# The gates' low-rank products as one fp32r product for each two tiles

### What is the reference?

```python
    def _L0_ffn_ref(x, W, Wp, bp, sim, temp, Wd0, Wu0, ...):
        base = jnp.einsum('bcd,od->bco', x, W)
        ...
        lw = jax.nn.softmax(logits, axis=1)
        top1 = jnp.argmax(lw, axis=1)
        ret = jnp.where(jnp.arange(E)[None, :] == top1[:, None], lw, 0.0)
        ...
        l = jnp.stack([jnp.einsum('bcr,or->bco', jnp.einsum('bcd,rd->bcr', x, d), u) for d, u in zip(downs, ups)], axis=2)
        res = jnp.sum(ret[..., None] * l, axis=2)
        return base + res
    x = L0_attn_x
    x = x + _layernorm(_L0_attn_ref(_layernorm(x, axis=-1), ...), axis=-1)
    x = x + _layernorm(_L0_ffn_ref(_layernorm(x, axis=-1), ...), axis=-1)
```

### What was edited?

A tile's lane grows to 64 columns: the gates rounded to fp32r twice, then what rounding left of them, then zeros. The up-weights stand beside them as rounded, remainder, rounded. The product is then fp32r over all 128 rows, one instruction for each two tiles, with the same `wu_z` for both halves. The gates now take two turns (two tiles each), one copy of twice the width, and three VectorE instructions in place of one, the last after a wait and placed behind `mean`. The up-weights are split once in the set-up.

```diff
-        wu_raw, wu_z = sb("wu_raw", [P, PT, LANE]), sb("wu_z", [P, PT, E])
+        wu_raw, wu_z, wu_spare = sb("wu_raw", [P, 2, 2, LANE]), sb("wu_z", [P, 2, E], F32R), sb("wu_spare", [P, E], F32R)
...
-        gated, gated_t = sb("gated", [P, PT, LANE]), sb("gated_t", [P, P])
+        gate, gated, gated_t = sb("gate", [P, PT, RANK]), sb("gated", [P, PT, 2 * LANE], F32R), sb("gated_t", [P, 2, P], F32R)
...
             def gated_copy(n):
                 act.wait_ge(dt_done, n + 1)
-                act.activation(gated_t[:, :], ps_d[:, 0:P], ACT.Copy).then_inc(dt_out, 1)
+                act.activation(gated_t[:, :, :].rearrange("p k c -> p (k c)"), ps_d[:, 0:2 * P], ACT.Copy).then_inc(dt_out, 1)
...
             def gates(n):
                 dve.wait_ge(route_link, n * 9 + 9)
-                dve.tensor_tensor(gated[:, :, 0:RANK], picked[:, :, :], rank_wide(total), ALU.mult).then_inc(gated_ready, 1)
+                dve.tensor_tensor(gate[:, :, :], picked[:, :, :], rank_wide(total), ALU.mult)
+                up = gated[:, :, :].rearrange("p t (s l) -> p t s l", s=2)[:, :, :, 0:RANK]
+                dve.tensor_tensor(up, picked[:, :, :].unsqueeze(2).to_broadcast([P, PT, 2, RANK]),
+                                  total[:, :].unsqueeze(2).unsqueeze(3).to_broadcast([P, PT, 2, RANK]), ALU.mult).then_inc(gate_up, 1)
+
+            def gates_low(n):
+                dve.wait_ge(gate_up, n + 1)
+                dve.tensor_tensor(gated[:, :, RANK:2 * RANK], gate[:, :, :], gated[:, :, 0:RANK].bitcast(F32), ALU.subtract).then_inc(gated_ready, 1)
...
                 elif part == 2:
                     dve.wait_ge(post_mm, 2)
-                    for t in range(PT):
-                        rr = slice(LANE * t, LANE * (t + 1))
-                        last = dve.tensor_copy(wu_z[rr, t, :], ps_z0[rr, 0:E])
+                    link(dve.tensor_copy(wu_spare[:, :], ps_z0[:, 0:E]), post_link)
+                    for t in range(2):
+                        up, low = slice(2 * LANE * t, 2 * LANE * t + LANE), slice(2 * LANE * t + LANE, 2 * LANE * (t + 1))
+                        dve.tensor_copy(wu_z[up, t, :], wu_spare[up, :].bitcast(F32))
+                        last = dve.tensor_tensor(wu_z[low, t, :], ps_z0[low, 0:E], wu_spare[low, :].bitcast(F32), ALU.subtract)
                     last.then_inc(post_dve, 1)
...
                 if has(a + 3):
                     mean(a + 3)
+                if done:
+                    gates_low(a - 2)
+                if has(a + 3):
                     variance(a + 3)
...
             def turn_gated(n, bank_free):
                 pe.wait_ge(gated_ready, n + 1)
                 pe.wait_ge(*bank_free)
-                pe.transpose(ps_d[:, 0:P], gated[:, :, :].rearrange("p t c -> p (t c)"), ident[:, :]).then_inc(dt_done, 1)
+                for k in range(2):
+                    last = pe.transpose(ps_d[:, k * P:(k + 1) * P],
+                                        gated[:, 2 * k:2 * k + 2, :].rearrange("p t c -> p (t c)").bitcast(F32), ident[:, :])
+                last.then_inc(dt_done, 1)
 
             def low_rank(n):
                 pe.wait_ge(dt_out, n + 1)
                 for k in range(2):
-                    r = slice(2 * k * LANE, 2 * (k + 1) * LANE)
-                    pe.matmul(ps_z[k][:, :, RW:ZW], gated_t[r, :], wu_z[r, 2 * k:2 * k + 2, :],
+                    pe.matmul(ps_z[k][:, :, RW:ZW], gated_t[:, k, :], wu_z[:, :, :],
                               start=False, stop=True, skip_group_check=True).then_inc(z_done, 1)
```

More of the change, by code:

```diff
@@ L158, in layer @@
             sem("route_link"), sem("logits_ready"), sem("exps_ready"), sem("gated_ready"))
+        gate_up = sem("gate_up")
         dt_done, dt_out, z_done, varz, eps_z, rstdz = (
@@ L217, in _ @@
             pool.memset(y_all[:, :, E:VW], (EPS * E) ** 0.5).then_inc(pool_consts, 1)
-            pool.memset(wu_raw[:, :, :], 0.0)
-            pool.memset(gated[:, :, :], 0.0)
-            pool.memset(wu_z[:, :, :], 0.0).then_inc(pool_consts, 1)
+            pool.memset(wu_raw[:, :, :, :], 0.0)
+            pool.memset(gated[:, :, :].bitcast(F32), 0.0)
+            pool.memset(wu_z[:, :, :].bitcast(F32), 0.0).then_inc(pool_consts, 1)
             pool.wait_ge(pool_consts, 5)
@@ L662, in later_weights @@
                     link(dve.tensor_tensor(sim_sq[:, :], sim_raw[:, :], sim_raw[:, :], ALU.mult), post_link)
-                    dve.tensor_copy(wu_raw[:, :, 0:RANK],
-                                    ffn_raw[:, E:E + RANK].unsqueeze(1).to_broadcast([P, PT, RANK])).then_inc(post_dve, 1)
+                    dve.tensor_copy(wu_raw[:, :, 0, 0:2 * RANK].rearrange("p t (s l) -> p t s l", s=2),
+                                    ffn_raw[:, E:E + RANK].unsqueeze(1).unsqueeze(2).to_broadcast([P, 2, 2, RANK]))
+                    dve.tensor_copy(wu_raw[:, :, 1, 0:RANK],
+                                    ffn_raw[:, E:E + RANK].unsqueeze(1).to_broadcast([P, 2, RANK])).then_inc(post_dve, 1)
                 elif part == 1:
@@ L1018, in later_weights @@
                     pe.wait_ge(post_dve, 2)
-                    pe.matmul(ps_z0[:, 0:E], wu_raw[:, :, :].rearrange("p t c -> p (t c)"), centre[:, :],
+                    pe.matmul(ps_z0[:, 0:E], wu_raw[:, :, :, :].rearrange("p t s c -> p (t s c)"), centre[:, :],
                               start=True, stop=True).then_inc(post_mm, 1)
```

### Where does the old version spend its time?

How to read it: one execution, slowest core, us unless ns; L and a number is a source line. 1 busy time by engine, 2 the same in 40 slices (tenths; PEclk the granted TensorE clock), 3 DMA queues, 4 the chain that set the end, 5 groups by cost and what they waited for, 6 DMA issues and landing times.

```text
span 157.3 us, 3061 instructions
## 1 busy us (share of the span) xinstructions
PE 132.0 (84%) x882; PEld 107.2 (68%) x882; DVE 130.2 (83%) x552; ACT 111.1 (71%) x372; POOL 85.0 (54%) x143
## 2 busy tenths in 40 slices
PE   0989589999899999999999999999999699157040
PEld 1567468887798788879878987888798488036010
DVE  6888879997979999999899987998888897844602
ACT  3566468969796997899699969997994795240130
POOL 5322527607475958686677758784665424524211
PEclk9999999999999999999999999999999999955555
DMA  4622420000000002000200020010001001001001
GB/s 101 198 80 86 116 67 6 0 0 0 6 0 2 0 0 71 0 0 2 71 2 0 2 69 0 0 67 6 0 2 67 4 0 67 0 0 67 2 0 67
DMA packets 5266, 4.83 MB, mean 31 GB/s; under 512 B 594, under 2 KB 5250, under 8 KB 5250
## 3 DMA queue, kind: packets, MB, share of 16 engines
q1 hardware_dynamic: 5104, 4.51, 9.2%
q10 hardware_dynamic: 146, 0.13, 0.3%
HBM read 2.54 MB, written 2.10 MB: 29 GB/s over the span
## 4 chain that ended last, share of the span: by engine, by line
PE 70%; DVE 13%; ACT 7%; POOL 4%; issue 2%; DMA 2%; POOLq 1%; DVEq 0%; ACTq 0%
PE ps_s L950 10%; PE ps_a L970 8%; PE ps_z L991 7%; PE ps_b L970 5%; PE ps_c L970 5%; PE ps_a L960 4%; PE ps_z L1004 4%; PE ps_b L960 3%; PE ps_s L981 2%; PE ps_c L960 2%; PE ps_s L939 2%; PE ps_d L927 2%; PE ps_d L929 2%; PE ps_d L928 2%; PE ps_b L920 2%
## 5 line engine op out<-in xcount | busy, mean ns | idle before, releaser
L355 ACT ACTIVATE probs<-ps_s,neg_max 128x256 f32<-128x256 f32 x64 | 27.1, 488 | 10.6 <-DVE neg_max L535 10.5
L535 DVE TENSOR_REDUCE neg_max<-ps_s 128x2 f32<-128x512 f32 x32 | 21.7, 682 | 1.1 <-PE ps_s L950 1.1
L950 PE MATMUL ps_s<-qk_t 64*128 64x256 f32 x128 | 18.1, 402 | 1.0 <-ACT probs L355 1.0
L970 PE MATMUL ps_a<-v_all,probs_t 128*128 128x129 f32 x128 | 17.6, 280 | 0.0
L970 PEld LDWEIGHTS ps_a<-v_all,probs_t 128*128 128x128 f32 x128 | 15.6, 191 | 2.3 <-issue 2.3
L991 PE MATMUL ps_z<-w_z,x_t 128*128 128x190 f32 x64 | 13.9, 352 | 2.2 <-DVE x_all L650 2.2
L650 DVE SCALAR_TENSOR_TENSOR x_all<-ps_z,rsz,x_all 128x128 f32<-128x128 f32 x32 | 9.4, 346 | 7.6 <-POOL rsz L263 7.6
L253 POOL TENSOR_TENSOR inv_norm<-norm,power 128x4 f32<-128x4 f32 x8 | 8.1, 1016 | 13.7 <-DVE norm L604 13.7
L950 PEld LDWEIGHTS ps_s<-qk_t 64*128 64x128 f32 x128 | 11.1, 186 | 6.1 <-issue 5.3
L555 DVE SCALAR_TENSOR_TENSOR x_all<-y_all,rsy,x_all 128x128 f32<-128x128 f32 x32 | 14.2, 463 | 1.1 <-POOL rsy L257 1.1
L257 POOL TENSOR_TENSOR rsy<-var_y,power 128x4 f32<-128x4 f32 x8 | 8.5, 1061 | 10.5 <-ACT sq_y L366 10.5
(11 more groups left out here) (255 smaller groups left out, 410.9 us busy)
## 6 DMA issues: line engine op xcount, KB each, us to landing
x_all<-x SPq DMA_DIRECT2D x7, 256.0 KB, 2.7
out<-x_all SPq DMA_DIRECT2D x7, 256.0 KB, 2.1
x_all<-x SPq DMA_DIRECT2D x2, 128.0 KB, 2.8
out<-x_all SPq DMA_DIRECT2D x2, 128.0 KB, 1.7
w_raw<-w_attn ACTq DMA_DIRECT2D x1, 128.0 KB, 2.8
w_raw<-w_attn SPq DMA_DIRECT2D x1, 128.0 KB, 2.9
bo_bp<-vectors SPq DMA_DIRECT2D x1, 80.0 KB, 3.5
ffn_raw<-w_ffn SPq DMA_DIRECT2D x1, 71.5 KB
```

Source lines behind the costliest of these rows:

```text
L355: last = act.activation(probs[:, u, j, :], ps_s[u % 2][:, j * T:(j + 1) * T], ACT.Exp, bias=neg_max[:, u, j:j + 1])
L535: dve.tensor_reduce(neg_max[:, u, :], ps_s[u % 2][:, :].rearrange("p (j k) -> p j k", j=TILES), AX.X, ALU.max, negate=True).then_inc(max_r ...
L950: last = pe.matmul(ps_s[h][:, j * T:(j + 1) * T], qk_t[r, b, 0, j * P:(j + 1) * P], qk_t[r, b, 1, :], start=True, stop=True)
L970: last = pe.matmul(unit_bank[u][:, j * VW:(j + 1) * VW], probs_t[:, u, i, j * P:(j + 1) * P], v_all[:, at:at + VW], start=(i == 0), stop=( ...
```

### How long did it take before?

| what | value |
|---|---|
| median of 3 runs | 158.54 us (158.47 to 159.1) |
| the profiled execution's own time | 159.12 us |
| its span | 157.3 us |
| TensorE busy | 132.0 us (84%) |
| VectorE busy | 130.2 us (83%) |
| ScalarE busy | 111.1 us (71%) |
| GpSimd busy | 85.0 us (54%) |
| chain that ended last, by engine | PE 70%, DVE 13%, ACT 7%, POOL 4% |
| TensorE, low-rank product (L1004), in that chain | 4.0% of the span |
| ScalarE copy of 128x512 out of PSUM (L361), mean | 605 ns |

### What happened to the run time?

About level: a run takes 0.27% less time than it did.

| kernel | median | runs |
|---|---|---|
| before | 159.03 us (157.77 to 159.39) | 20 |
| changed | 158.59 us (158.24 to 158.79) | 20 |

The ratio is 0.9973, 95% interval 0.9962 to 0.9983: 0.43 us faster (0.27% of 159.03). The profiled runs stand 0.69 us apart (159.12 and 158.43 us), somewhat more than the medians.

What follows compares the result with a forecast made beforehand. TensorE was taken to set the pace in passes 2 to 7, VectorE close behind. Gains of 0.1 us in passes 2 to 4, 0.2 each in 5 to 7, zero in drained passes: 0.7 us less, 157.9 us, range 156.8 to 159.2.

Steps and rivals of the forecast that it cites:

- the half per cent called likeliest: Whole kernel: a time within 0.5% of the old one, chance 0.44, against 0.40 for faster and 0.16 for slower.
- In passes 2 to 4 that uses up its 0.5 us of idle time, so the period can't shrink by more than 0.05 us: Passes 2 to 4: VectorE's added gates work, 0.45 us, fills its idle time; 0.1 us gained in all.
- The outcome that the forecast named as the way to the slower side: Passes 2 to 4 lose 0.3 us each, drained passes 0.2 us each, nothing gained elsewhere: 159.8 us; slower had chance 0.16.
- The weights' set-up costs VectorE little, off the path: Set-up: the added VectorE work on the weights was taken as small and off the path, with no size given.
- The product frees about 0.38 us of TensorE, 0.27 net of the second turn: TensorE, each full pass: product from 0.63 to 0.25 us, second turn of the gates adds about 0.11 us.
- 0.2 us each in passes 5, 6 and 7: Passes 5 to 7, where TensorE was taken to set the pace: each 0.2 us shorter.
- The drained passes come out at zero: Two drained passes: product saves about 0.75 us; VectorE 0.45, second turn 0.2 and wider copy 0.1 us cancel it.

### Why was the forecast near in time and wrong in how it got there?

The forecast was 157.9 us: 0.7 us gained on a starting time of 158.54, which is 157.84. Measured was a gain of 0.43 us, from 159.03 to 158.59, in the forecast direction and within the half per cent called likeliest. The nearness is luck: one stretch lost 0.9 us against the forecast, and gains elsewhere, most of it one that the sum didn't hold, made up for it.

In the profiled runs the changed kernel is 0.57 us ahead before the first gate is worked out, loses 0.79 us in passes 2 to 4, gains 0.94 in passes 5 to 7 and is even in the two drained passes, 8 and 9, in which no attention is left.

**The main cause.** The changed kernel gains because of its set-up, hardly because of its loop. With only extra VectorE work of the kind in the new set-up added to the old kernel, the time fell by 0.46 us (ratio 0.9967, 0.9954 to 0.9979), as much as the whole change brought (0.9973, 0.9962 to 0.9983). The loop's cheaper product and its later gates nearly cancel. With the two extra VectorE instructions of the gates and their wait left out of the changed kernel it took 156.87 us, 2.1 us under the old one; with VectorE's part of the loop alone added to the old kernel it took 161.50 us, 2.55 us above it. In passes 2 to 4 the two instructions push VectorE through a second stall beside GpSimd, and a pass takes 0.26 us more than in the old kernel in spite of the cheaper product. With GpSimd's rotation of queries and keys (the rope) cut short there, the same change was worth 2.3 us (158.66 to 156.34), and those passes took 14.20 us instead of 14.90.

**"In passes 2 to 4 that uses up its 0.5 us of idle time, so the period can't shrink by more than 0.05 us", 0.1 us gained in all: the step that failed.** The passes grew, from 14.64 to 14.90 us, 0.79 us in all. The step weighed 0.45 us of new work against VectorE's idle time. But VectorE was not full when the passes grew: it was busy 14.43 of 14.90 us, and TensorE stood idle for 0.39. What grew was the path through VectorE, and part of it was waiting for GpSimd. `ve`, a variance of four elements a partition, stood at 0.66 us in the old kernel, where it takes 0.16 in pass 1. In the changed kernel both `ve` and `mean`, a little ahead of it, are stretched, to 0.69 and 0.71 us, and the last of the gates' instructions comes behind the stalled `mean`. The outcome that the forecast named as the way to the slower side, VectorE as the limit with late gates at 0.3 us a pass, is what happened in these three passes. Moving the last gates' instruction ahead of `mean` didn't help (158.58 us), since it then took the stall itself, 0.65 us instead of 0.21.

**"The weights' set-up costs VectorE little, off the path": the second step that failed.** It does cost little, but it moves GpSimd's rope, which had started 0.02 us ahead of two of VectorE's residuals in pass 1, to 0.19 us behind their start. In the old kernel a rope instruction started at 39.20 us and the residuals at 39.22, and both residuals waited (1.67 us for the pair). In the changed kernel the residuals start at 39.24 and the rope at 39.43, and only one waits (1.08 us). The pair ends 0.57 us earlier, and that is the whole lead at the first gates. It is a gain of phase, not of work, and another change to the start could take it away again.

**The product frees about 0.38 us of TensorE, 0.27 net of the second turn: the size nearly right, one term missing.** The product holds TensorE for 0.24 to 0.36 us where it held it for 0.63, and the two turns take 0.22 to 0.34 instead of 0.11 where TensorE doesn't wait. The sum had no term for the eight products behind it, which take 0.89 us instead of 1.09. From the turn to the end of those eight, TensorE takes 2.36 us instead of 2.72 in pass 5, and the same with the rope cut short. There TensorE sets the pace in both kernels, and a pass took 14.20 us instead of 14.55: 0.35 us.

**0.2 us each in passes 5, 6 and 7: 0.6 forecast, 0.94 measured.** They gained 0.32, 0.68 and -0.06 us. Pass 5 has no statistics to make on VectorE, TensorE leads, and the product pays. Part of pass 6 is where the mark falls: the passes are counted on VectorE, and from one product of the gates on TensorE to the next that stretch took 13.43 us instead of 13.86, 0.43 us less. The rest isn't explained here.

**The drained passes come out at zero: right in its terms, and helped by the clock.** At the half clock (granted 0.50), where both kernels are in pass 9, the product's part fell from 1.27 to 0.59 us, about the 0.75 us forecast; the gates took 0.45 us more, the turns 0.21 and the copy 0.10. That adds up to 0.08 us lost, and pass 9 with the end took 11.60 us instead of 11.46. Pass 8 came out 0.12 us shorter since in the changed kernel the clock fell only behind the turns (0.45 us for both instead of 0.70). With the same work in another order and the clock down before the turns, pass 8 took 12.98 us, 0.12 more than in the old kernel.

What stays open: when the clock falls differs from run to run, and only the profiled runs show the moment. In the profiled run with the set-up work alone, turn and product ran at the half clock in both drained passes, as in the old kernel's, and it took 158.76 us against 159.12, 0.36 us less. How much of the medians' 0.43 and 0.46 us hangs on the clock wasn't separated.

### What carries over to other kernels?

Before adding small instructions to VectorE, look at how long its smallest ones take next to GpSimd's: a four-element instruction at 0.66 us beside others at 0.16 is waiting, and the busy share counts that as work (with the rope cut short, the same 63 instructions of a pass fell from 14.43 to 13.41 us). When an engine that is busy throughout is relieved, ask what the next limit is in the same stretch; here it lay within 0.1 us of the first, so relieving TensorE alone brought nothing in those passes, cutting GpSimd's stalls alone 0.1 us a pass, and both together 0.4. And a change that gains before its own part of the kernel has run has gained by phase: test the set-up alone before crediting the loop. Where the clock halves in the drained passes, compare a term only between runs at the same granted clock.

### What was unexpected of the hardware?

A VectorE instruction with both inputs in SBUF stood until the end of a GpSimd product of 128x256 (0.71 us instead of 0.16; with that product cut to 128x32, 0.24), but one beside GpSimd's power of 128x4, which itself takes 1.00 us, wasn't held up at all (0.22 us). GpSimd's own products took 0.73 us whether VectorE waited or not. Whether a pair of residuals cost 1.08 or 1.67 us hung on 0.2 us in the start of the rope.

Eight fp32 products behind the old product of the gates (four records on 64 rows) took 1.09 us; behind the new one (two records on 128 rows) they took 0.89. Why isn't shown.
